# A fifteenth split tile, and three of a chunk's sixteen layer-1 sums on ScalarE

**Profile.** How to read it: one execution, slowest core, us unless ns; L and a number is a source line. 1 busy time by engine, 2 the same in 40 slices (tenths; PEclk the granted TensorE clock), 3 DMA queues, 4 the chain that set the end, 5 groups by cost and what they waited for, 6 DMA issues and landing times.

```text
span 1988.3 us, 27624 instructions
## 1 busy us (share of the span) xinstructions
PE 1972.2 (99%) x7110; PEld 1338.4 (67%) x7110; DVE 1912.4 (96%) x976; ACT 1719.6 (86%) x3219; POOL 1503.3 (76%) x891
## 2 busy tenths in 40 slices
PE   8999999999999999999999999999999999999999
PEld 3567667677677676676676676676676676676664
DVE  5999999999999999999999999999999999999982
ACT  4898898898998988988988988988988988988972
POOL 3687787787787787787787787787887877877850
PEclk9999999999999999999999999999999999999999
DMA  7654554545554554554555554545545545545520
GB/s 226 212 177 177 202 174 174 206 171 174 203 176 172 206 175 173 206 175 173 205 175 174 206 174 175 204 175 176 201 173 179 194 176 180 191 177 180 202 75 1
DMA packets 106340, 355.10 MB, mean 179 GB/s; under 512 B 25938, under 2 KB 66802, under 8 KB 82131
## 3 DMA queue, kind: packets, MB, share of 16 engines
q1 hardware_dynamic: 96050, 343.34, 47.7%
q0 software_dynamic: 8192, 8.40, 2.7%
q10 hardware_dynamic: 2080, 3.17, 0.5%
HBM read 313.12 MB, written 16.78 MB: 166 GB/s over the span
## 4 chain that ended last, share of the span: by engine, by line
PE 98%; ACT 1%; DMA 0%; POOL 0%; ACTq 0%; issue 0%; POOLq 0%
PE acc L638 95%; PE acc L627 1%; PE acc L698 1%; PE h_a L731 1%; PE acc L731 1%; PE h_b L731 1%; DMA w_sb<-in_w_whole 0%; ACT high L751 0%; POOL low L345 0%; ACT acc L795 0%; ACT h_b L769 0%; ACT h_a L786 0%; PE acc L633 0%; ACT x L877 0%; ACTq L738 0%
## 5 line engine op out<-in xcount | busy, mean ns | idle before, releaser
L345 POOL TENSOR_TENSOR low<-cut,high 128x1024 fp32r<-128x1024 f32 x504 | 1198.5, 2413 | 365.0 <-DVE low L562 303.1
L751 ACT ACTIVATE high<-cut 128x2048 fp32r<-128x2048 f32 x378 | 720.3, 1923 | 58.7 <-PE acc L638 47.7
L638 PE MATMUL acc<-whole,w_sb 128*128 128x512 f32 x1512 | 679.2, 592 | 0.0
L638 PE MATMUL acc<-high,w_high 128*128 128x512 f32 x1512 | 495.7, 409 | 3.1 <-ACT high L751 3.1
L638 PEld LDWEIGHTS acc<-whole,w_sb 128*128 128x128 f32 x1512 | 285.8, 189 | 286.5 <-issue 271.3
L638 PE MATMUL acc<-high,w_low 128*128 128x512 f32 x1512 | 468.8, 391 | 0.0
L638 PE MATMUL acc<-low,w_high 128*128 128x512 f32 x1512 | 458.7, 425 | 1.4 <-POOL low L345 1.4
L638 PEld LDWEIGHTS acc<-low,w_high 128*128 128x128 f32 x1512 | 284.1, 188 | 114.0 <-issue 47.4
L638 PEld LDWEIGHTS acc<-high,w_high 128*128 128x128 f32 x1512 | 284.8, 188 | 91.7 <-issue 31.1
L638 PEld LDWEIGHTS acc<-high,w_low 128*128 128x128 f32 x1512 | 284.4, 188 | 62.6
L333 POOL DMA_INDIRECT gath<-in_tables,rows_sb x256 | 254.1, 993 | 69.3 <-issue 59.1
(11 more groups left out here) (64 smaller groups left out, 1429.0 us busy)
## 6 DMA issues: line engine op xcount, KB each, us to landing
front<-x_twice SPq DMA_DIRECT2D x126, 1024.0 KB, 5.5
back<-x_twice SPq DMA_DIRECT2D x63, 2048.0 KB, 8.8
x<-x_twice SPq DMA_DIRECT2D x63, 512.0 KB, 3.8
x_twice<-gath SPq DMA_DIRECT2D x256, 64.0 KB, 1.6
squares_parts<-squares_high SPq DMA_DIRECT2D x504, 32.0 KB
squares_parts<-squares_low SPq DMA_DIRECT2D x252, 32.0 KB
gath<-in_tables,rows_sb POOLq DMA_INDIRECT x256, 5.9
back<-x_twice SPq DMA_DIRECT2D x8, 256.0 KB, 8.6
```

Of the source, the lines that this page charges most:

```text
L345: op = pool.tensor_tensor(l[:, e, :], made(c, unit)[:, e, :], h[:, e, :].bitcast(f32), ALU.subtract)
L638: last = pe.matmul(acc[:, cols], w, x[:, cols], start=start, stop=stop)
L751: act.activation(h[:, 0:n, :], made(c, unit)[:, 0:n, :], ACT.Copy).then_inc(high_made, 1)
```

**Old kernel.**

- time, median of 3 runs: 1989.98 us (1989.93 to 1990.4)
- profiled execution, its own time: 1990.17 us
- its span in the trace: 1988.3 us
- granted TensorE clock: 0.999 of full
- TensorE busy: 1972.2 us (99%)
- VectorE busy: 1912.4 us (96%)
- ScalarE busy: 1719.6 us (86%)
- GpSimd busy: 1503.3 us (76%)
- chain that ended last, matmuls of line 638: 95%
- low part on GpSimd (line 345), mean: 2413 ns

**Reference program.**

```python
x0 = h = inputs                                   # batch x 32 x 64
for i in range(2):
    z = einsum('bhd,bmd->bhmd', h, x0).reshape(batch, H * M, dim)
    out = relu(einsum('bcd,oc->bod', z, Ws[i]) + bs[i][None, :, None])   # 128 outputs
    if i == 0:
        h = out[:, :64, :]
        finals.append(out[:, 64:, :])
    else:
        finals.append(out)
return sum(concatenate(finals, axis=1), axis=-1)  # over the 64 values
```

**Modification.** The tile `a0`, element 0, becomes a split tile, with its low part on GpSimd. TensorE uses the parts of layer 1 in another order. ScalarE makes three of a chunk's sixteen layer-1 sums by ReLU with accumulated output, ahead of the ReLU over the other thirteen, which VectorE sums. ScalarE's order within a step changes too: the second half of the layer-0 sums comes after the high part of `a3`. The buffers of high and low parts are counted separately: three pairs and three single tiles for the high parts, two and two for the low parts (three pairs and two single tiles of each before).

```diff
@@ -20,9 +20,9 @@
 
 L0 = [("l0", 0), "squares", ("l0", 1)]
 L1 = [("b", 0), ("b", 1), ("b", 2), ("a", 0), ("a", 1), ("a", 2), ("a", 3), ("b", 3)]
-L1_USES = [("b", 0), ("a", 0), ("b", 1), ("b", 3), ("b", 2), ("a", 1), ("a", 2), ("a", 3)]
-
-POOL_LOWS = {("b", 0): 2, ("b", 1): 2, ("b", 2): 2, ("l0", 1): 2}
+L1_USES = [("b", 0), ("b", 1), ("b", 3), ("b", 2), ("a", 0), ("a", 1), ("a", 2), ("a", 3)]
+
+POOL_LOWS = {("b", 0): 2, ("b", 1): 2, ("b", 2): 2, ("a", 0): 1, ("l0", 1): 2}
 DVE_LOWS = {("a", 1): 1, ("a", 2): 2, ("a", 3): 1, ("l0", 0): 2}
 SPLIT = {u: POOL_LOWS.get(u, DVE_LOWS.get(u)) for u in L0 + L1 if u in POOL_LOWS or u in DVE_LOWS}
 SPLIT_TILES = sum(SPLIT.values())
@@ -40,10 +40,11 @@
 FIRST += [(h, (k, j)) for h in range(HALVES0) for k in "ba" for j in (2, 3)]
 FIRST_SLOTS = 6
 WARM = 12
+DVE_SUMS = 13
 RING_WHOLE = 4
 RING_CUT = 3
-PARTS = 3
-SINGLES = 2
+HIGHS, LOWS = 3, 2
+HIGH_ONES, LOW_ONES = 3, 2
 SQUARE_MOVES = 3 * GROUPS
 BANK = 512
 BANKS = COLS // BANK
@@ -79,10 +80,10 @@
         back = sb("back", [128, BACK, COLS])
         whole = [sb(f"whole{r}", [128, PAIR, COLS]) for r in range(RING_WHOLE)]
         cut = [sb(f"cut{r}", [128, PAIR, COLS]) for r in range(RING_CUT)]
-        high = [sb(f"high{r}", [128, PAIR, COLS], f32r) for r in range(PARTS)]
-        low = [sb(f"low{r}", [128, PAIR, COLS], f32r) for r in range(PARTS)]
-        high_one = [sb(f"high_one{r}", [128, 1, COLS], f32r) for r in range(SINGLES)]
-        low_one = [sb(f"low_one{r}", [128, 1, COLS], f32r) for r in range(SINGLES)]
+        high = [sb(f"high{r}", [128, PAIR, COLS], f32r) for r in range(HIGHS)]
+        low = [sb(f"low{r}", [128, PAIR, COLS], f32r) for r in range(LOWS)]
+        high_one = [sb(f"high_one{r}", [128, 1, COLS], f32r) for r in range(HIGH_ONES)]
+        low_one = [sb(f"low_one{r}", [128, 1, COLS], f32r) for r in range(LOW_ONES)]
         squares = cut[RING_CUT - 1][0:FIELDS, 1, :]
         squares_full = sb("squares_full", [128, PER_GROUP * DIM])
         squares_high = sb("squares_high", [128, PER_GROUP * DIM], f32r)
@@ -249,12 +250,19 @@
                 return cut[place(cut_units, RING_CUT, c, unit)[0]]
             return whole[place(whole_units, RING_WHOLE, c, unit)[0]]
 
-        def parts(c, unit):
+        def high_of(c, unit):
             if SPLIT[unit] == PAIR:
-                r, last = place(cut_units, PARTS, c, unit)
-                return high[r], low[r], last
-            r, last = place(single_units, SINGLES, c, unit)
-            return high_one[r], low_one[r], last
+                r, last = place(cut_units, HIGHS, c, unit)
+                return high[r], last
+            r, last = place(single_units, HIGH_ONES, c, unit)
+            return high_one[r], last
+
+        def low_of(c, unit):
+            if SPLIT[unit] == PAIR:
+                r, last = place(cut_units, LOWS, c, unit)
+                return low[r], last
+            r, last = place(single_units, LOW_ONES, c, unit)
+            return low_one[r], last
 
         def cut_weights(unit):
             if unit[0] == "l0":
@@ -336,7 +344,8 @@
                     ).then_inc(gathered[p], 16)
 
             def low_part(c, unit):
-                h, l, last = parts(c, unit)
+                h, _ = high_of(c, unit)
+                l, last = low_of(c, unit)
                 if last:
                     pool.wait_ge(unit_used, count(order, c, last[1], last[0]))
                 pool.wait_ge(high_made, count(split_units, c, unit))
@@ -369,6 +378,7 @@
                     low_squares(ahead(c))
                 low_part(c, ("b", 1))
                 low_part(c, ("b", 2))
+                low_part(c, ("a", 0))
                 if exists(after(ahead(c))):
                     gather(after(ahead(c)))
                 if exists(ahead(c)):
@@ -564,8 +575,8 @@
 
             def sums1(c):
                 dve.wait_ge(relu1_made, number(c) + 1)
-                dve.tensor_reduce(feats1[:, bass.ds(number(c) * CHUNK, CHUNK)],
-                                  acc1[:, :].rearrange("p (b d) -> p b d", d=DIM),
+                dve.tensor_reduce(feats1[:, bass.ds(number(c) * CHUNK, DVE_SUMS)],
+                                  acc1[:, 0:DVE_SUMS * DIM].rearrange("p (b d) -> p b d", d=DIM),
                                   mybir.AxisListType.X, ALU.add).then_inc(summed1, 1)
 
             dve.wait_ge(w0_in, 48)
@@ -646,7 +657,7 @@
 
             def high_use(c, unit, acc, start=False):
                 n = SPLIT[unit]
-                high_p, _, _ = parts(c, unit)
+                high_p, _ = high_of(c, unit)
                 pe.wait_ge(high_made, count(split_units, c, unit))
                 for e in range(n):
                     w_h, w_l = split_weights(w_high, unit)[:, e, :], split_weights(w_low, unit)[:, e, :]
@@ -657,7 +668,7 @@
 
             def low_use(c, unit, acc, stop=False):
                 n = SPLIT[unit]
-                _, low_p, _ = parts(c, unit)
+                low_p, _ = low_of(c, unit)
                 if unit in POOL_LOWS:
                     pe.wait_ge(pool_low_made, count(pool_lows, c, unit))
                 else:
@@ -682,16 +693,17 @@
                 high_use(c, ("b", 0), acc1, start=True)
                 high_use(c, ("b", 1), acc1)
                 low_use(c, ("b", 0), acc1)
-                whole_use(c, ("a", 0))
+                high_use(c, ("a", 0), acc1)
                 high_use(c, ("b", 2), acc1)
                 low_use(c, ("b", 1), acc1)
                 high_use(c, ("a", 1), acc1)
                 whole_use(c, ("b", 3))
                 low_use(c, ("b", 2), acc1)
+                low_use(c, ("a", 0), acc1)
                 low_use(c, ("a", 1), acc1)
                 high_use(c, ("a", 2), acc1)
+                low_use(c, ("a", 2), acc1)
                 high_use(c, ("a", 3), acc1)
-                low_use(c, ("a", 2), acc1)
                 low_use(c, ("a", 3), acc1, stop=True)
 
             for _ in range(WARM):
@@ -743,7 +755,7 @@
             act.dma_start(b1_sb[:, :], b1).then_inc(bias_in, 16)
 
             def high_part(c, unit):
-                h, _, last = parts(c, unit)
+                h, last = high_of(c, unit)
                 if last:
                     act.wait_ge(unit_used, count(order, c, last[1], last[0]))
                 act.wait_ge(unit_made, count(pairs, c, unit))
@@ -802,7 +814,12 @@
                     act.wait_ge(first_used, len(FIRST))
                 else:
                     act.wait_ge(unit_used, count(order, c, L1_USES[-1]))
-                act.activation(acc1[:, :], acc1[:, :], ACT.Relu, bias=b1_sb[:, 0:1]).then_inc(relu1_made, 1)
+                for b in range(DVE_SUMS, CHUNK):
+                    cols = acc1[:, b * DIM:(b + 1) * DIM]
+                    act.activation(cols, cols, ACT.Relu, bias=b1_sb[:, 0:1],
+                                   accum_out=feats1[:, bass.ds(number(c) * CHUNK + b, 1)])
+                n = DVE_SUMS * DIM
+                act.activation(acc1[:, 0:n], acc1[:, 0:n], ACT.Relu, bias=b1_sb[:, 0:1]).then_inc(relu1_made, 1)
 
             act.wait_ge(w0_in, 48)
             act.activation(w0_sq_parts[0:FIELDS, :], w0_sq_sb, ACT.Copy)
@@ -851,15 +868,16 @@
                 if exists(ahead(c)):
                     square(ahead(c))
                 high_part(c, ("b", 2))
+                high_part(c, ("a", 0))
                 if exists(after(c)):
                     sums0(after(c), 0, CHUNK // 2)
                 high_part(c, ("a", 1))
-                if exists(after(c)):
-                    sums0(after(c), CHUNK // 2, CHUNK)
                 high_part(c, ("a", 2))
                 if exists(ahead(c)):
                     lift(ahead(c))
                 high_part(c, ("a", 3))
+                if exists(after(c)):
+                    sums0(after(c), CHUNK // 2, CHUNK)
                 if exists(after(c)):
                     spread_b(after(c))
                 if exists(ahead(c)):
```

**Estimate beforehand.** TensorE was taken to set the pace, a chunk falling from 29.96 to 29.62 us. From 1990 us, 21.5 us were subtracted over 63 chunks and 2 us added for waits and extra weights: 1970.5 us, range 1966 to 1982.

**Effect.** The kernel needs nearly the same time, 0.17% more.

| | before | after |
|---|---|---|
| time, median | 1990.41 us (16 runs) | 1993.97 us (16 runs) |
| ratio, 95% interval | | 1.0017 [1.0011, 1.0024] |
| span of the profiled execution | 1988.3 us | 1992.2 us |
| one chunk, from one layer-1 sum to the next, mean of 13 from the first sum after 600 us | 29.967 us | 30.013 us |

The kernel is 0.17% slower, by 3.6 us. The forecast was 1970.5 us, about 20 us faster, with a range of 1966 to 1982; the result lies 12 us above that range.

The account below looks back on a forecast made before the run.

Parts of the forecast that it names:

- GpSimd's free time: GpSimd, one more low part of about 2.4 us per chunk: fits, as it is busy 76%, about 7 us free.
- late arrivals and extra weights: Whole run: 2 us allowed for waits where other engines now arrive late and for extra split weights at the start.
- TensorE's saving of 0.34 us per chunk: Steady loop: one tile goes from 1.72 us whole to 1.38 us split, about 21.5 us over 63 chunks.
- ScalarE as the strongest danger: Three sums ahead of ReLU close a ring with VectorE and TensorE, costing 0.4 us more than saved: about 2015 us; slower 0.07.
- plus 1.7 us: ScalarE per chunk: added high part and three sums, less a shorter ReLU, against 2.11 us of waiting for TensorE.
- VectorE at 29.6 to 29.7 us: VectorE per chunk: nearly full, its sum of 1.2 us loses about 0.22 us, so it about matches TensorE's shorter chunk.

**Why the prediction was wrong.**

**The main cause.** The change makes TensorE's work per chunk shorter, as forecast, but it puts a low part of 2.35 us on GpSimd ahead of the four gathers (the indirect DMAs that fetch the embeddings), and so moves them into the time in which VectorE subtracts its own low parts. There the third and the fourth gather get through only 0.82 to 0.83 us after the subtraction in which they start has ended: they take 1.90 and 3.04 us in place of 0.95. With one operand of VectorE's low parts of `a1`, `a2` and `a3` read from PSUM instead of SBUF, and nothing else of size or order changed, all gathers took 0.94 to 0.96 us and the kernel 1973.6 us, against 1993.97 us. That difference of 20 us is the gain that was missed.

**How 0.83 us of one gather sets the pace.** It closes a ring, read from the timeline of the kernel after: VectorE starts `b2` at 1003.46 and is fully busy until its last low part ends at 1027.83 (24.37 us); the fourth gather, held until then, ends at 1028.66 (0.83 us); GpSimd's two low parts of layer 0 run from 1028.68 to 1033.47 (4.79 us); only then is the product tile free that VectorE's next `b2` writes, and it starts at 1033.49. With 0.02 us ahead of each of the last two steps the sum is 30.03 us. Without the held gather GpSimd starts 0.25 us after VectorE's last low part, as it did in the kernel before, and by an estimate from these numbers the ring would last 24.37 + 0.25 + 4.79 + 0.02 = 29.43 us, less than the 29.68 us which TensorE and VectorE then need.

A held gather costs nothing by itself. With GpSimd's low part of `a0` left out, two gathers were still held and took 1.65 and 1.90 us, but the last one was over 2.5 us before VectorE's last low part ended, and the kernel took 1973.7 us.

**The step that failed: GpSimd's free time was taken as room for the new low part** ("it is busy 76% of the span, about 7 us free per chunk"); for late arrivals and extra weights together the sum had 2 us, and this one wait cost 20 us. The free time was there, but not for use at that price. Of it 4.98 us was one wait, from the last gather (1020.07) to the end of VectorE's last low part, and during almost all of it VectorE ran low parts with two operands in SBUF. GpSimd's gathers do not pass through that time at their usual price. A share of busy time over the span could not tell this; the timeline of before, with the gathers at 1015 to 1020 and the low parts at 1018 to 1025, could.

**TensorE's saving of 0.34 us per chunk: right.** Where the hold-up was taken away by an operand in PSUM, or cost nothing because GpSimd's low part of `a0` was left out, the chunk fell from 29.967 to 29.675 us, a saving of 0.29 us where 0.34 us had been worked out from the weight loads; whether the other 0.05 us is TensorE's or that of VectorE, which is as full, is not shown. The time of 1973.6 us lies 3 us above the forecast 1970.5 us and within its range. In the change itself TensorE has the same matmuls and waits instead: 30.01 us for work that took 29.68 us there.

**ScalarE as the strongest danger: wrong.** The prediction's way to a slower kernel was that the three sums ahead of the ReLU make a ring of ScalarE, VectorE and TensorE, with about 2015 us. They take ScalarE's wait ahead of its layer-1 work from 2.11 to 0.27 us, so the margin was used up nearly as forecast (plus 1.7 us). But with all sums put back on VectorE and the tile still split the kernel still took 1992.71 us, and with the sums on ScalarE and the gathers free it took 1973.6 us. The forecast had the right kind of danger, a ring, but not the engines that closed it.

**VectorE at 29.6 to 29.7 us: right, and hidden.** The prediction had VectorE follow the shorter chunk, 0.22 us of its sum taken off. Without the hold-up VectorE is busy 399.7 of 400 us at a chunk of 29.68 us: it is as full as TensorE. In the change it waits 0.31 to 0.33 us per chunk for GpSimd, so the 0.2 us taken off its sum bought nothing.

The Trainium skill, "SBUF — State Buffer", section "Who interferes with whom", says that a VectorE instruction with two SBUF inputs contends with a GpSimd instruction that reads SBUF, and that one with at most one SBUF input does not, outside of the two-port modes. The traces agree: a gather takes 1.90 and 3.04 us beside subtractions with two SBUF inputs and 0.94 us beside those with one. The same section reports that `tensor_tensor` did not stall a DMA in its probe. For these gathers, which read their row numbers from SBUF, the measurement differs, and it decides.

**What to carry to other kernels.**

Before work is moved to an engine with free time, look at what lies in that time: a helper's idle stretch beside a partner's instructions that hold it up can't be filled at the usual price. Look also at what is queued behind the new work on the same engine, since that moves by as much as the new work takes, here from beside products, where a gather took 0.95 us, to beside subtractions that hold it up to 3.04 us. A wait that closes a loop of engines (here GpSimd's for VectorE's last low part) has to be checked for what may now come after it.

**What the runs showed of the hardware.**

- An indirect gather of 128 rows takes GpSimd 0.94 to 0.96 us. Started while VectorE subtracts two SBUF tiles, it ends 0.81 to 0.83 us after that subtraction, in the kernel after (1.90 and 3.04 us) and in the one without GpSimd's low part of `a0` (1.65 and 1.90 us) alike. So 0.81 to 0.83 of its 0.94 us still lie ahead when the subtraction ends: it is held almost from its start, and not slowed.
- The hold depends on where VectorE's operand lies and not on how long it works: with one of two operands in PSUM the subtraction of 128 x 2048 takes the same 2.28 us and the gather beside it 0.94 us. VectorE's products, with one operand in PSUM as well, leave it at 0.94 to 0.95 us.
- In these traces what counts is the subtraction that runs when the gather starts, and not one that starts after it. In the kernel after, the first gather started at 1020.91, 0.14 us ahead of a subtraction, and took 0.96 us; the third, once let go, ended while the next subtraction ran. In the kernel before, the fourth started at 1019.05, when a subtraction had 0.22 us to go, and took 1.02 us.
